# Second routing moved from a block of its own into the second attention, in groups of eight tiles

**Profiler page.** One profiled execution on the slowest core, in us unless ns is written; L12 is line 12 of the kernel. 1 busy time (PEld: TensorE's weight loads), 2 busy tenths in 40 slices (PEclk: granted clock), 3 DMA queues, 4 the chain that ended last, 5 costly groups with the idle time before them and its releaser, 6 DMA issues. The chain is left out here.

```text
span 1519.4 us, 22022 instructions
## 1 busy us (share of the span) xinstructions
PE 1268.2 (83%) x6723; PEld 974.5 (64%) x6724; DVE 805.7 (53%) x1606; ACT 605.4 (40%) x1150; POOL 547.8 (36%) x626
## 2 busy tenths in 40 slices
PE   5789897339999999976579999999999519999996
PEld 3235344326766666643358888888888418999996
DVE  4585645552222222216257777777776166666662
ACT  2433321001112121222256666666665205665562
POOL 2110100012222222130457777777766423433321
PEclk9998887559999999986679999999999668999998
DMA  5000000842221212100001111111110324533300
GB/s 159 4 1 28 28 1 28 298 155 59 60 64 59 66 58 66 50 8 0 28 21 32 52 53 53 53 49 50 52 46 32 134 92 129 177 129 103 110 16 6
DMA packets 71625, 99.04 MB, mean 65 GB/s; under 512 B 13788, under 2 KB 58460, under 8 KB 71168
## 3 DMA queue, kind: packets, MB, share of 16 engines
q1 hardware_dynamic: 59071, 65.71, 13.0%
q0 software_dynamic: 11648, 32.14, 7.2%
q10 hardware_dynamic: 832, 0.26, 0.1%
HBM read 67.74 MB, written 31.46 MB: 65 GB/s over the span
## 5 line engine op out<-in xcount | busy, mean ns | idle before, releaser
L1498 POOL TENSOR_TENSOR a1m_rstd<-a1m_var,a1m_power 128x18 f32<-128x18 f32 x39 | 126.7, 3247 | 88.6 <-DVE a1m_var L1801 88.6
L1600 PE MATMUL a_y_ps<-a_vwo,a1m_eT 128*128 128x256 f32 x640 | 144.6, 382 | 0.0
L1127 ACT ACTIVATE e_hT<-e_hT_ps 128x512 f32<-128x512 f32 x72 | 43.2, 600 | 248.9 <-PE e_hT_ps L1083 248.8
L1105 PE MATMUL e_y_ps<-e_w,e_hT 128*128 x576 | 133.3, 385 | 0.0
L1091 PE MATMUL e_h_ps<-e_w,e_xT 128*128 x288 | 132.2, 603 | 0.9 <-ACT e_xT L1121 0.9
L1600 PEld LDWEIGHTS a_y_ps<-a_vwo,a1m_eT 128*128 128x128 f32 x640 | 120.2, 192 | 15.1
L1105 PEld LDWEIGHTS e_y_ps<-e_w,e_hT 128*128 128x128 f32 x576 | 106.6, 190 | 15.0
L1157 DVE TENSOR_TENSOR e_y<-e_y_ps,e_b_b 128x256 f32<-128x256 f32 x72 | 30.6, 425 | 143.7 <-PE e_y_ps L1105 143.7
L2017 PE MATMUL e_y_ps<-e_w_hi,e_hT_hi 128*128 128x256 f32 x320 | 92.5, 289 | 12.8 <-DVE e_hT_lo L2148 12.8
L1151 DVE TENSOR_TENSOR e_h<-e_h_ps,e_b_b 128x512 f32<-128x512 f32 x72 | 49.8, 691 | 97.5 <-PE e_h_ps L1091 97.5
L1995 POOL DMA_INDIRECT out_dram<-e_y,e_target x40 | 42.9, 1073 | 161.9 <-DVE e_y L2167 161.9
(11 more groups left out here) (276 smaller groups left out, 3078.4 us busy)
## 6 DMA issues: line engine op xcount, KB each, us to landing
x_sb<-in_L_ffn_w_dram SPq DMA_DIRECT2D x16, 1024.0 KB
y_scratch<-e_y SPq DMA_DIRECT2D x72, 128.0 KB, 1.8
xn_scratch<-a0m_xn SPq DMA_DIRECT2D x4, 1024.0 KB, 4.5
e_w<-in_L_ffn_W_dram SPq DMA_DIRECT2D x2, 2048.0 KB, 10.5
e_w<-in_L_ffn_W_dram SPq DMA_DIRECT2D x4, 1024.0 KB, 15.4
xm_scratch<-a1m_xn SPq DMA_DIRECT2D x32, 128.0 KB, 1.7
xm_scratch<-x_sb SPq DMA_DIRECT2D x32, 128.0 KB
out_dram<-x_sb SPq DMA_DIRECT2D x32, 128.0 KB
```

Source lines behind the costliest of these rows:

```text
L1105: last = pe.matmul(y_ps[:, b, 0:D], hT[:, b, j * P:(j + 1) * P], w2[:, j, es[b], :], start=(j == 0), stop=(j == HC - 1))
L1498: pool.tensor_tensor(rstd[:, b, :], var[:, b, :], power[:], ALU.pow).then_inc(rstd_ready, 1)
L1600: last = pe.matmul(y_ps[:, t % 2, 0:D], eT[:, j, :], vwo[:, n, j, :], start=(j == 0), stop=(j == JT - 1))
```

**Starting point.**

| what | value |
|---|---|
| time, median of 3 runs | 1517.28 us (1516.09 to 1518.02) |
| profiled execution: time, span | 1521.12 us, 1519.4 us |
| PE busy over the span | 1268.2 us, 83% |
| DVE / ACT / POOL busy | 805.7 / 605.4 / 547.8 us |
| main loop of attention 1, 1053 to 1178 us: PE, DVE, POOL busy | 119.20, 88.78, 88.75 of 125 us |
| second routing: small DVE instructions, 128x32 and 128x256 | 0.18 to 0.19 us, 0.42 us |
| second routing: 31 bf16 products for ranks, 32 for the list | 3.31 us, 4.93 us |
| granted PE clock, 1053 to 1178, 1200 to 1215, 1215 to 1260 us | 1.00, 0.54, 0.60 |

**Task.**

```python
x = x + xattn_0(layernorm(x), ctx)
x = x + ffn_0(layernorm(x))               # 8 experts, top 2
x = x + xattn_1(layernorm(x), ctx)        # 16 heads of 64, 77 context rows
x = x + ffn_1(layernorm(x))               # below, x: 4096 tokens of 256
...
# ffn_1: E = 8, DFF = 1024
capacity = int(np.ceil(1.25 * T / num_experts))          # 640
logits = jnp.einsum('td,ed->te', tokens, gate_w)
probs = jax.nn.softmax(logits, axis=-1)
expert_idx = jnp.argmax(probs, axis=-1)
mask = jax.nn.one_hot(expert_idx, num_experts)
ranks = jnp.cumsum(mask, axis=0) - 1.0
keep = (ranks < capacity) * mask
...
h = jax.nn.relu(jnp.einsum('ecd,edh->ech', dispatch, w1) + b1[:, None, :])
expert_out = jnp.einsum('ech,ehd->ecd', h, w2) + b2[:, None, :]
ans = jnp.einsum('tec,ecd->td', combine_weights, expert_out)   # gate * expert output
```

**Change tried.** The second routing has no block any more. Inside the main loop, after each batch of eight tiles (n = 1, 2, 3, and n = 4 behind the last tile) its logits are routed in three slots of the next batch: slot 4 subtracts the maximum (exponent on ACT), slot 5 chooses experts on DVE, counts ranks on PE (with the counts of earlier groups as a first product) and finds slots on DVE; slot 6 builds one-hot rows and columns on DVE, multiplies on PE, and DVE adds the 128x200 result to a table in SBUF. The products write into free columns of the last scores bank and stand ahead of the scores in PE's order. The last group runs in slots 4 to 6 behind the loop, and five small DVE instructions finish the table. Expert 0's weights are loaded in the last batch; expert 1's weights, the biases and the rounding of expert 0's weights move to the start of the experts' block. POOL makes the router's constants at the start of the main loop. The DVE semaphore chain is now shared by the blocks.

```diff
+        w1 = experts_1_raw(nc, top, x_sb, D, H1, KC)
+        r1 = router_1(nc, top, E, CAP, TILES1, TB, NT)
         with ExitStack() as routes:
             a1 = attention_1_weights(nc, routes, D, KC, INNER)
             r0 = routes_of(nc, "r0", routes, 2, TILES0, None, NT)
@@ -127,16 +132,13 @@
                 w0 = experts_0_weights(nc, expert_weights, E, D, H0, KC)
                 route(nc, sems, "r0", r0, z_all, 2, E, TILES0, None, NT,
                       lambda sp: load_experts_0(sp, w0, W10, b10, W20, E, D, H0, KC, a1, Wk1))
-                experts_0(nc, xn_dram, y0_dram, ident, r0, w0, b20, E, D, H0, KC, TILES0, a1, Wq1, Wv1, Wo1, HD1)
-            attention_1(nc, passed, a1, bo1, gq1, betaq1, gk1, betak1, gate1, x_sb, ident, ctxT, y0_dram,
-                        r0, z_all, xm_dram, out, NB, L, D, S, NT, KC, HEADS, HD1, INNER, E)
-        with ExitStack() as routes:
-            r1 = routes_of(nc, "r1", routes, 1, TILES1, CAP, NT)
-            w1 = experts_1_weights(nc, routes, x_sb, E, D, H1, KC)
-            route(nc, sems, "r1", r1, z_all, 1, E, TILES1, CAP, NT,
-                  lambda sp: load_experts_1(sp, w1, W11, b11, W21, b21, E, D, H1, KC),
-                  lambda act: split_expert_0_high(act, w1, 2 * D * H1 // P))
-            experts_1(nc, passed, xm_dram, out, ident, r1, w1, W11, W21, E, D, H1, KC, CT)
+                experts_0(nc, sems, xn_dram, y0_dram, ident, r0, w0, b20, E, D, H0, KC, TILES0, a1, Wq1, Wv1, Wo1, HD1)
+            attention_1(nc, sems, passed, a1, bo1, gq1, betaq1, gk1, betak1, gate1, x_sb, ident, ctxT, y0_dram,
+                        r0, z_all, xm_dram, out, NB, L, D, S, NT, KC, HEADS, HD1, INNER, E, r1,
+                        lambda sp: load_expert_1(sp, w1, W11, W21, 0, 0))
+        with ExitStack() as late:
+            experts_1_weights(nc, late, w1, E, D, H1, KC)
+            experts_1(nc, passed, xm_dram, out, ident, r1, w1, W11, b11, W21, b21, E, D, H1, KC, CT)
...
+def constants_1(pool, r, chain_sem):
+
+    pool.iota(r.iota_e[:], [[1, r.E]], base=-r.E, channel_multiplier=0, allow_small_or_imprecise_dtypes=True)
+    pool.iota(r.base[:], [[r.CAP, r.E]], base=0, channel_multiplier=0, allow_small_or_imprecise_dtypes=True)
+    pool.iota(r.iota_p[:], [[1, P]], base=0, channel_multiplier=0, allow_small_or_imprecise_dtypes=True)
+    pool.iota(r.iota_t[:], [[1, r.TILES]], base=0, channel_multiplier=0, allow_small_or_imprecise_dtypes=True)
+    pool.iota(r.iota_i[:], [[1, r.iota_i.shape[1]]], base=0, channel_multiplier=0, allow_small_or_imprecise_dtypes=True)
+    pool.iota(r.own_p[:], [[0, 1]], base=0, channel_multiplier=1, allow_small_or_imprecise_dtypes=True)
+    pool.memset(r.counts[:], 0.0)
+    pool.memset(r.table[:], 0.0)
+    pool.memset(r.ones[:], 1.0)
+    pool.memset(r.lower[:], 1.0).then_inc(chain_sem, 1)
+    pool.wait_ge(chain_sem, 3)
+    pool.affine_select(out=r.lower[:], in_=r.lower[:], compare_op=ALU.is_gt, fill=0.0, base=0,
+                       pattern=[[1, P]], channel_multiplier=-1).then_inc(chain_sem, 1)
+
+
+def choose_experts(dve, chain, r, hot_ready):
+
+    N, E = r.TB, r.E
+    chain.link(dve.tensor_reduce(r.m2[:], r.t1[:], AX.X, ALU.add))
+    chain.link(dve.reciprocal(r.m3[:], r.m2[:]))
+    chain.link(dve.tensor_tensor(r.p[:], r.t1[:], per_token(r.m3[:], N, E), ALU.mult))
+    chain.link(dve.tensor_reduce(r.gate[:], r.p[:], AX.X, ALU.max))
+    chain.link(dve.tensor_tensor(r.t1[:], r.p[:], per_token(r.gate[:], N, E), ALU.is_equal))
+    chain.link(dve.tensor_tensor(r.t2[:], r.t1[:], per_expert(r.iota_e, N, E), ALU.mult))
+    chain.link(dve.tensor_reduce(r.m1[:], r.t2[:], AX.X, ALU.min))
+    chain.link(dve.tensor_tensor(r.hot[:], per_expert(r.iota_e, N, E), per_token(r.m1[:], N, E), ALU.is_equal))
+    dve.tensor_copy(r.hot_all[:], r.hot[:]).then_inc(hot_ready, 1)
+
+
+def count_ranks(pe, r, ps):
+
+    N, E = r.TB, r.E
+    hot = r.hot_all[:, :, :].rearrange("p i e -> p (i e)")
+    pe.matmul(ps[:, 0:N * E].rearrange("p (i e) -> p i e", e=E), r.ones[:], per_expert(r.counts, N, E),
+              start=True, stop=False, skip_group_check=True)
+    for s in range(1, N):
+        pe.matmul(ps[:, s * E:N * E], r.ones[:], hot[:, 0:(N - s) * E], start=False, stop=False, skip_group_check=True)
+    return pe.matmul(ps[:, 0:N * E], r.lower[:], hot, start=False, stop=True, skip_group_check=True)
+
+
+def find_slots(dve, chain, r, ranks):
+
+    N, E = r.TB, r.E
+    chain.step(dve.tensor_scalar(r.t2[:], ranks, float(r.CAP), FAR, ALU.is_ge, ALU.mult))
+    chain.link(dve.tensor_tensor(r.slots[:], ranks, per_expert(r.base, N, E), ALU.add))
+    chain.link(dve.tensor_tensor(r.slots[:], r.slots[:], r.t2[:], ALU.add))
+    chain.link(dve.tensor_tensor(r.t1[:], r.hot[:], r.slots[:], ALU.mult))
+    chain.link(dve.tensor_reduce(r.m1[:], r.t1[:], AX.X, ALU.add))
+    chain.step(dve.tensor_reduce(r.added[:], r.hot_all[:, :, :].rearrange("p i e -> p e i"), AX.X, ALU.add))
+    chain.link(dve.tensor_copy(r.mi[:], r.m1[:]))
+    chain.link(dve.tensor_tensor(r.counts[:], r.counts[:], r.added[:], ALU.add))
+    chain.step(dve.tensor_scalar(r.ti[:], r.mi[:], P.bit_length() - 1, None, ALU.logical_shift_right))
+    chain.link(dve.tensor_scalar(r.bi[:], r.mi[:], P - 1, None, ALU.bitwise_and))
+    chain.step(dve.tensor_copy(r.tf[:], r.ti[:]))
+    chain.link(dve.tensor_copy(r.bf[:], r.bi[:]))
+
+
+def place_tokens(dve, chain, r, i, listed):
+
+    N, T = r.TB, r.TILES
+
+    def tiles(a):
+        return a.rearrange("p (i a) -> p i a", a=1).to_broadcast([P, N, T])
+
+    chain.step(dve.tensor_tensor(r.in_row[:], r.bf[:, :].rearrange("p (i a) -> p i a", a=1).to_broadcast([P, N, P]),
+                                 r.iota_p[:, :].rearrange("p (a q) -> p a q", a=1).to_broadcast([P, N, P]), ALU.is_equal))
+    chain.link(dve.tensor_tensor(r.in_tile_f[:], tiles(r.tf[:]),
+                                 r.iota_t[:, :].rearrange("p (a q) -> p a q", a=1).to_broadcast([P, N, T]), ALU.is_equal))
+    chain.step(dve.tensor_tensor(r.in_tile[:, :, 0, :], r.in_tile_f[:], tiles(r.iota_i[:, N * i:N * i + N]), ALU.mult))
+    chain.step(dve.tensor_scalar(r.in_tile[:, :, 1, :], r.in_tile_f[:], r.own_p[:, 0:1], None, ALU.mult))
+    for part in range(3):
+        chain.link(dve.tensor_copy(r.part[:], r.gate[:]))
+        if part < 2:
+            chain.step(dve.tensor_tensor(r.gate[:], r.gate[:], r.part[:], ALU.subtract))
+            chain.link(dve.tensor_tensor(r.in_tile[:, :, 2 + part, :], r.in_tile_f[:], tiles(r.part[:]), ALU.mult))
+        else:
+            dve.tensor_tensor(r.in_tile[:, :, 2 + part, :], r.in_tile_f[:], tiles(r.part[:]), ALU.mult).then_inc(listed, 1)
+
+
+def list_group(pe, r, ps):
+    for i in range(r.TB):
+        last = pe.matmul(ps, r.in_row[:, i, :], r.in_tile[:, i, :, :].rearrange("p a t -> p (a t)"),
+                         start=(i == 0), stop=(i == r.TB - 1))
+    return last
+
+
+def finish_table(dve, chain, r):
+    chain.step(dve.tensor_tensor(r.table[:, 2, :], r.table[:, 2, :], r.table[:, 3, :], ALU.add))
+    chain.link(dve.scalar_tensor_tensor(r.token[:], r.table[:, 0, :], float(P), r.table[:, 1, :], ALU.mult, ALU.add))
+    chain.link(dve.tensor_tensor(r.table[:, 2, :], r.table[:, 2, :], r.table[:, 4, :], ALU.add))
+    chain.link(dve.tensor_scalar(r.token_f[:], r.table[:, 2, :], 0.0, FAR, ALU.is_le, ALU.mult))
+    chain.link(dve.tensor_tensor(r.target[:], r.token[:], r.token_f[:], ALU.add))
+
+
...
+            RANK_AT, LIST_AT = BEHIND + 1, BEHIND + 2
+            rank_ps = s_ps[:, SB - 1, 512 - TB * E:512]
+            list_ps = s_ps[:, SB - 1, 512 - 5 * r1.TILES:512]
+            assert (G - 3 * (SB - 1)) * WC + 5 * r1.TILES <= 512
+
+            def routed(n):
+
+                return 1 <= n <= NB
+
...
-                for k in range(BEHIND):
+                for k in range(BEHIND + 3):
                     slot(NB, k)
...
+                constants_1(pool, r1, root_consts)
...
+                    if n == NB - 1 and k == 0:
+
+                        sp.wait_ge(x_out, 32 * (TB * n - 1))
+                        load_next(sp)
 
...
                 def scores(n, k, t):
                     wait(pe, freed["qT"], n, t, 2, 2)
                     wait(pe, s_taken, n, t - 1)
+                    if routed(n) and k == RANK_AT:
+                        ranks(n)
+                    if routed(n) and k == LIST_AT:
+                        tokens(n)
                     for g in range(G):
                         last = pe.matmul(s_ps[:, g // 3, (g % 3) * WC:(g % 3 + 1) * WC], qT[:, g, :],
                                          k_pairs[:, n + t // TB, g, :], start=True, stop=True)
                     last.then_inc(s_done, 1)
+
+                def ranks(n):
+                    pe.wait_ge(routing, 3 * n - 1)
+                    if n == 1:
+                        pe.wait_ge(root_consts, 4)
+                    count_ranks(pe, r1, rank_ps).then_inc(ranked, 1)
+
+                def tokens(n):
```

(120 more changed lines are left out.)

**Forecast.** In the attention's main loop PE was taken as the limit, 119.20 of 125 us busy; before the experts PE waits for one chain. Sum: 1517 - 19 (block, net) + 24 (groups 23, constants 1) = 1522 us, range 1507 to 1532.

**Outcome.** Slower: a run takes 1.3% more time than it did.

The change made the kernel slower: 1537.01 us, median of 4 runs (1534.04 to 1540.77), against 1517.65 us before (1516.09 to 1518.88); ratio 1.0132, 95% interval 1.0105 to 1.0158 (ratios here are those on record; they lie up to 0.4% from the quotient of the medians beside them). The prediction had the side right and the size wrong: 1522 us, range 1507 to 1532.

The account below looks back on a forecast made before the run.

Parts of the forecast that it names:

- The block that goes: Between the last logits and the experts' start: 40 us becomes 15.5 us, so the experts' block starts 24.5 us earlier.
- The start of the experts: At the experts' block: PE and DVE wait first for both biases, landing behind expert 1's weights; 5.5 us go back.
- The constants on POOL: POOL making the router's constants at the start of the main loop: adds about 1 us.
- A group inside the loop: Attention's main loop: routing one group delays work PE needs, 7 to 9 us each, 23 us for three groups.
- VectorE's part: DVE work ahead of what PE needs, per group: choosing 1 to 2 us, finding 2, placing 3.5.
- TensorE's small products: PE's own small products for routing inside the loop: add 1.6 us a group.
- slack: Main loop: xT_lo ends at 101.97 and PE's projection takes it at 103.19, leaving 1.2 us.
- The other side: Main loop: DVE's wait for scores hides most placing, a group costs 4 us, time 1511 us; chance of faster 0.30.

**Why the prediction was wrong.**

The main cause of the outcome: three groups of routing (a group is eight tiles) inside the attention loop cost PE 34.2 us (13.0, 13.2 and 8.0), against a net gain of 18.9 us at the block that went (25.7 saved, 6.8 given back). VectorE works in order, and its choosing, finding and placing stood ahead of results that TensorE waited for. With the same VectorE work moved to where VectorE waits for the scores anyway, two groups cost 1.1 us each instead of 13.0 and 13.2, and the kernel took 1507.48 us, 0.9968 (0.9933 to 1.0002) of the time before.

- **The block that goes: right.** The forecast was 40 us down to 15.5 behind the last logits. Measured: 40.07 to 14.39 us.
- **The start of the experts: right in mechanism, a little small.** The forecast was 5.5 us given back, as PE and DVE wait for a bias that now lands behind other loads. Measured: 6.8 us; PE waited 17.96 us for that bias, which landed 14.3 us after its issue.
- **The constants on POOL: not settled, and small.** The forecast was 1 us. POOL made them from 728.7 to 730.3 us, ahead of the loop's first maximum over the scores, which came 1.3 us earlier than before; as that point lay anywhere from 761.1 to 773.8 us in the six profiles, 1 us cannot be seen there.
- **A group inside the loop: the step that failed.** The forecast was 7 to 9 us a group, 23 in all; measured 34.2 us. That TensorE would wait for VectorE was right. What failed is the price: TensorE's clock was put at nothing, VectorE's part was too small, and the sum was too low, as the forecast's own terms add to 8.1 to 9.1 us a group, 24 to 27 us for three. The measured parts are read from PE's timeline in slots 5 and 6. In a slot without routing the projection of the queries starts 7.57 us behind the maximum over the scores and takes 3.11 us. In group 1 it started 9.64 and 14.88 us behind and took 3.11 and 5.67 us; in group 2 it started 10.02 and 13.90 us behind and took 4.66 and 4.90 us.

| part of a group's cost | forecast, us | group 1, us | group 2, us |
|---|---|---|---|
| VectorE: the projection starts late (choosing, finding, placing) | 6.5 to 7.5 | 9.4 | 8.8 |
| TensorE's clock: the projection takes longer | 0 | 2.6 | 3.3 |
| the rest (TensorE's small products) | 1.6 | 1.1 | 1.1 |
| sum | 8.1 to 9.1 | 13.0 | 13.2 |

  VectorE's part is most of the cost. The clock, which the forecast left out, is the larger part of the miss: 5.9 us in the two groups, against some 4 us by which VectorE's part exceeded its forecast. Behind its waits PE fell to 1.2 GHz. With useless products in these waits the clock stayed at 2.4 GHz, the projection took 3.1 us in every slot, and two groups cost 22.2 us instead of 26.2; VectorE's part was 2.0 us longer in that run, which is why 4.0 us and not 5.9 came back. In the change VectorE's part came out larger because its pieces took longer in the loop than the forecast had them: placing 5.1 us where 4.3 was forecast, finding 3.57 us in group 1 and 2.60 in group 2 where 2.6 was forecast, and ahead of choosing VectorE waited 0.98 and 0.41 us for ScalarE's exponent. That the forecast took slack off both finding and placing, 1.4 us in all where their one chain has 1.2 (the time from VectorE's result to PE's use of it before the change), matters little.

  The Trainium skill (TensorE: Matmul & The Clock Gate, section "HAM oscillation — how this bites in real kernels") describes a matmul kernel whose waits between bursts send the clock to half, so that each burst starts slowly. There the waits are for DMA, 3 to 5 us in the Trainium skill's drawing. The trace agrees in kind, behind a shorter wait and one for VectorE: granted clock 0.53 from 975.4 to 988.8 us, behind 2.73 us of wait, and full clock where the waits were filled.
- **The other side** (VectorE's wait for the scores hides most of the work, 4 us a group, 1511 us) did not come about as the change orders the work, since that wait stands behind what PE needs. It is what happens when the pieces are put right in front of that wait: 1.1 us a group.

What stays open: the two slower executions of the change, near 1540 us, have no trace. Finding and placing were not moved one at a time. Group 3, in the slots where the loop runs out, cost 8.0 us, and that was not split into VectorE's part and the clock's.

**What to carry to other kernels.**

Idle time of an engine can be used only from the point in its order where it idles: find the wait, put the new work directly in front of it, in pieces no longer than it (here 2.2 to 2.8 us), and let the consumers follow a slot or two later. Before adding work to an engine that is busy for 70% of a slot, follow the chain from its new instructions to the next thing that the limiting engine waits for, and allow for pieces that take longer there (finding took 2.27 us behind the loop and 2.60 to 3.74 us in it). If the limiting engine is TensorE, price what follows its wait at half clock as well: here that was 2.6 and 3.3 us of a group's 13.

**What the runs showed of the hardware.**

Some short VectorE instructions took longer while POOL normalized the exponentials (`e_n`). `r_slots` took 0.75 us and the product behind it 0.80 us in the loop, in group 1 of the change:

```profile
968.89 2.56 POOL L1643 TENSOR_TENSOR a1m_e_n<-a1m_e,a1m_rsum 128x616 f32<-128x616 f32 x3
...
969.46 0.75 DVE L1030 TENSOR_TENSOR r_slots<-r_slots,r_t 128x64 f32<-128x64 f32 x1
970.24 0.80 DVE L1031 TENSOR_TENSOR r_t<-r_hot,r_slots 128x64 f32<-128x64 f32 x1
```

Behind the loop, with POOL idle, the same two took 0.22 and 0.23 us, from 1239.33 us on. With the work moved into VectorE's wait they ran beside another POOL instruction, on 18 columns, and took 0.22 and 0.23 us too, so not all of POOL's work does it:

```profile
981.08 3.26 POOL L1671 TENSOR_TENSOR a1m_rstd<-a1m_var,a1m_power 128x18 f32<-128x18 f32 x1 [2.88 <-DVE a1m_var L2025]
981.27 0.22 DVE L1030 TENSOR_TENSOR r_slots<-r_slots,r_t 128x64 f32<-128x64 f32 x1
```

Finding took 3.57, 2.60 and 3.74 us in groups 1 to 3 of the change and 2.27 us behind the loop; in group 2, `e_n` ended 0.8 us after finding began. The Trainium skill (SBUF — State Buffer, section "Who interferes with whom") says that a VectorE instruction with two SBUF inputs contends with a GpSimd instruction that reads SBUF, as its second input comes through a shared read interface. The lines under `e_n` agree with that in time, and those under `a1m_rstd`, which reads SBUF as well, show no such delay; no run here took POOL's work away, so the cause is argued and not shown.
